# Attention scores contracted over 64 rows of TensorE instead of a zero-padded 128

**Trace summary.** The page is one execution under the profiler, slowest core; times in us unless marked ns, Lnnn a source line. Parts: engine busy times, 40 slices in busy tenths (PEclk is TensorE's granted clock), DMA queues, the critical chain, the costliest instruction groups (busy, mean ns, idle before and its releaser), DMA issues.

```text
span 1031.0 us, 16768 instructions
## 1 busy us (share of the span) xinstructions
PE 928.1 (90%) x3778; PEld 533.3 (52%) x3779; DVE 852.2 (83%) x1941; ACT 662.5 (64%) x1511; POOL 205.4 (20%) x394
## 2 busy tenths in 40 slices
PE   3998899998999999899999999999994888899998
PEld 2643444444444444444444444444443677577777
DVE  7499989998998999899899989989994767466665
ACT  2386677877878777777777768777774556222222
POOL 2000024500222221112222110000000200455553
PEclk9899899999999999999999999999996999899999
DMA  9311111111122211111222111121113444111111
GB/s 323 111 42 41 47 41 42 42 47 42 52 77 78 54 54 57 52 52 57 96 54 57 57 52 41 46 73 52 43 42 93 116 111 110 46 46 43 46 46 39
DMA packets 119898, 67.45 MB, mean 65 GB/s; under 512 B 72224, under 2 KB 113184, under 8 KB 115488
## 3 DMA queue, kind: packets, MB, share of 16 engines
q1 hardware_dynamic: 104224, 53.24, 17.9%
q0 software_dynamic: 4096, 8.40, 3.0%
q10 hardware_dynamic: 11520, 5.25, 1.8%
HBM read 16.52 MB, written 50.33 MB: 65 GB/s over the span
## 4 chain that ended last, share of the span: by engine, by line
PE 63%; issue 12%; DVE 6%; ACT 5%; DMA 1%; DVEq 1%; POOL 0%; ACTq 0%; SPq 0%; POOLq 0%
PE ps L716 33%; PE ps L671 8%; PE ps L836 6%; PE ps L822 5%; PE ps L782 4%; DVE masked L962 3%; PE ps L829 3%; ACT kz L542 2%; ACT ex L598 2%; PE ps L793 2%; PE ps L721 2%; DVE zero_mark L951 1%; PE ps L777 1%; PE ps L788 1%; DVE nmax L962 1%
## 5 line engine op out<-in xcount | busy, mean ns | idle before, releaser
L716 PE MATMUL ps<-qT,kz 128*128 128x512 f32 (+3 forms) x1536 | 573.9, 509 | 47.3 <-DVE nmax L962 31.5
L598 ACT ACTIVATE ex<-masked,nmax 128x512 f32<-128x512 f32 (+7 forms) x512 | 392.3, 768 | 30.2 <-DVE nmax L962 16.4
L716 PEld LDWEIGHTS ps<-qT,kz 128*128 128x128 f32 x1536 | 257.5, 191 | 295.4 <-issue 201.2
L962 DVE CUSTOM_DVE_ANT_0 masked<-ps,zero_mark 128x512 f32<-128x512 f32 (+7 forms) x512 | 370.5, 751 | 7.8 <-DVE zero_mark L951 7.8
L951 DVE TENSOR_SCALAR zero_mark<-ps 128x1024 bf16<-128x1024 f32 (+3 forms) x320 | 299.7, 953 | 56.6 <-PE ps L721 53.3
L450 POOL COPY all_nmax<-nmax 128x16 f32 (+1 forms) x32 | 6.6, 207 | 613.8 <-ACT ex L598 613.8
L721 PE MATMUL ps<-tri_bf,ident_bf 128*128 128x128 bf16 x512 | 112.2, 219 | 0.0
L585 ACT ACTIVATE copied_sc<-ps 128x896 bf16<-128x896 f32 x64 | 51.9, 811 | 88.8 <-PE ps L721 88.8
L542 ACT ACTIVATE kz<-ps 64x1024 f32<-64x1024 f32 x64 | 65.2, 1018 | 58.4 <-PE ps L671 58.1
L598 ACT ACTIVATION_READ_ACCUMULATOR ex<-masked,nmax 128x1 f32 x512 | 96.2, 188 | 0.0
L659 ACT ACTIVATE ex<-ps 128x1024 f32<-128x1024 f32 x32 | 32.8, 1024 | 98.7 <-PE ps L829 98.7
(11 more groups left out here) (114 smaller groups left out, 726.8 us busy)
## 6 DMA issues: line engine op xcount, KB each, us to landing
exps_dram<-ex SPq DMA_DIRECT2D x32, 1024.0 KB, 3.9
routed_dram<-zero_row SPq DMA_DIRECT2D x1, 5120.0 KB, 25.8
xg<-routed_dram SPq DMA_DIRECT2D x80, 64.0 KB, 1.9
expert_out_dram<-qT ACTq DMA_DIRECT2D x80, 64.0 KB, 1.6
x_sb<-x_dram SPq DMA_DIRECT2D x4, 512.0 KB, 5.8
out_dram<-prod SPq DMA_DIRECT2D x32, 64.0 KB, 1.6
gate_up_sb<-gate_up_dram SPq DMA_DIRECT2D x1, 1536.0 KB, 7.4
down_sb<-down_dram SPq DMA_DIRECT2D x1, 1024.0 KB, 9.5
```

The costliest lines, as they stand in the source:

```text
L598: ins = nc.scalar.activation(ex[:, s, h * SEQ + P * i:(h + 1) * SEQ], masked[:, n % MASKED, off:off + width(i)], ACT.Exp, bias=nmax[:, s, ...
L716: nc.tensor.matmul(ps[:, at + lo:at + hi], kz[:, s, h, P * i:P * (i + 1)], qT[:, s, P * i + lo:P * i + hi], start=True, stop=lo > 0)
L962: ins = nc.vector.tensor_tensor_reduce(out=masked[:, n % MASKED, off:off + width(i)], in0=ps[:, slot * 2 * BANK + off:slot * 2 * BANK + of ...
```

**Starting point.**

| | before |
|---|---|
| median of 3 runs | 1028.77 us |
| profiled execution, its own time | 1032.91 us |
| its span | 1031.0 us |
| PE busy | 928.1 us (90%) |
| PEld busy | 533.3 us (52%) |
| DVE busy | 852.2 us (83%) |
| ACT busy | 662.5 us (64%) |
| mean granted clock | 0.977 |

**Task.**

```
xn = layernorm(x)
Q = einsum('bse,ned->nbsd', xn, WQ)          # n = 16 heads, d = 64
K = einsum('bse,ned->nbsd', xn, WK)
scores = einsum('nbsd,nbSd->nbsS', K, Q) / sqrt(64)
scores = triu(scores)
scores = where(scores == 0, finfo.min, scores)
attn = softmax(scores, axis=-1)
v_down = einsum('nbss,nbsd->nbsd', attn, einsum('bse,ned->nbsd', xn, WV_down))
s = xn + mean_n(einsum('nbsd,nde->nbse', v_down, WV_up))
g = silu(top-2-of-16 expert layer(xn))
out = x + s * g
```

**Modification.** K is no longer padded: one copy writes `kT` for both heads. The scores of a head contract the 64 rows that hold it. The triangle is added by two matmuls over the same 64 rows: one with the head's half of the identity and the triangle, one with a swapped pair for the other half. GpSimd builds the swapped constants in place of the zeros of `kz`, and the expert layer's scratch tiles that lay in `kz` move to `kT` and a buffer of their own.

```diff
-        kz = sb("kz", [P, SETS, 2, SEQ])
+        kT = sb("kT", [P, SETS, SEQ])
+        gate_buf = sb("gate_buf", [P, 2, WAYS, INNER])
...
+            step(nc.gpsimd.memset(swapped_ident[:, :], 0.0))
+            step(nc.gpsimd.memset(swapped_tri[:, :], 0.0))
+            for h in range(2):
+                half, base = slice(h * HDIM, (h + 1) * HDIM), (1 - h) * HDIM
+                nc.gpsimd.affine_select(out=swapped_ident[half, :], in_=swapped_ident[half, :], compare_op=ALU.not_equal, fill=1.0,
+                                        base=base, pattern=[[-1, P]], channel_multiplier=1).then_inc(triangles, 1)
+                nc.gpsimd.affine_select(out=swapped_tri[half, :], in_=swapped_tri[half, :], compare_op=ALU.is_ge, fill=NEG,
+                                        base=-base, pattern=[[1, P]], channel_multiplier=-1).then_inc(triangles, 1)
...
-            for h in range(2):
-                other = slice((1 - h) * HDIM, (2 - h) * HDIM)
-                nc.gpsimd.memset(kz[other, :, h, :], 0.0).then_inc(zeros, 1)
...
-                if k == 0:
-                    ins = nc.scalar.activation(qT[:, s, :], src, ACT.Copy)
-                else:
-                    for h in range(2):
-                        d = slice(h * HDIM, (h + 1) * HDIM)
-                        ins = nc.scalar.activation(kz[d, s, h, :], src[d, :], ACT.Copy)
-                ins.then_inc(qk_ready, 1)
+                nc.scalar.activation((qT, kT)[k][:, s, :], src, ACT.Copy).then_inc(qk_ready, 1)
...
-                nc.tensor.matmul(ps[:, at + lo:at + hi], kz[:, s, h, P * i:P * (i + 1)], qT[:, s, P * i + lo:P * i + hi],
+                d = slice(h * HDIM, (h + 1) * HDIM)
+                nc.tensor.matmul(ps[:, at + lo:at + hi], kT[d, s, P * i:P * (i + 1)], qT[d, s, P * i + lo:P * i + hi],
                                  start=True, stop=lo > 0)
...
-            def triangle(slot, off):
-                at = slot * 2 * BANK + off
-                return nc.tensor.matmul(ps[:, at:at + P], ident_bf[:, :], tri_bf[:, :], start=False, stop=True)
+            def triangle(slot, h, off):
+                at, d = slot * 2 * BANK + off, slice(h * HDIM, (h + 1) * HDIM)
+                nc.tensor.matmul(ps[:, at:at + P], ident_bf[d, :], tri_bf[d, :], start=False, stop=False)
+                return nc.tensor.matmul(ps[:, at:at + P], swapped_ident[d, :], swapped_tri[d, :], start=False, stop=True)
...
-                            ins = triangle(slot, off)
+                            ins = triangle(slot, h, off)
```

More of the change, by code:

```diff
@@ L139, in program @@
         tri_bf = sb("tri_bf", [P, P], BF16)
+        swapped_ident = sb("swapped_ident", [P, P], BF16)
+        swapped_tri = sb("swapped_tri", [P, P], BF16)
         earlier_bf = sb("earlier_bf", [P, P], BF16)
@@ L178, in within @@
             return flat[:, start:end].rearrange(f"p ({names}) -> p {names}", **{f"b{k}": n for k, n in enumerate(shape)}), end
[L181 to L184, removed]
+        xgT, end = within(kT, 0, WAYS, P)
+        hT, end = within(kT, end, WAYS, P)
+        th, yv = gate_buf[:, 0, :, :], gate_buf[:, 1, :, :]
         yo, end = within(qT, 0, WAYS, EMB)
@@ L221, in program @@
         out_done = [sem(f"out_done{r}") for r in range(RING)]
-        consts, zeros, zero_row_set, list_zero, hm_zero = sem("consts"), sem("zeros"), sem("zero_row_set"), sem("list_zero"), sem("hm_zero")
-        dve_step, pool_step = sem("dve_step"), sem("pool_step")
+        consts, zero_row_set, list_zero, hm_zero = sem("consts"), sem("zero_row_set"), sem("list_zero"), sem("hm_zero")
+        triangles, dve_step, pool_step = sem("triangles"), sem("dve_step"), sem("pool_step")
         centred, squared, var_ready, std_ready = sem("centred"), sem("squared"), sem("var_ready"), sem("std_ready")
@@ L358, in _ @@
                                     base=0, pattern=[[1, P]], channel_multiplier=-1).then_inc(consts, 1)
+            step(nc.gpsimd.memset(swapped_ident[:, :], 0.0))
[6 more added lines that the diff above has]
+                                        base=-base, pattern=[[1, P]], channel_multiplier=-1).then_inc(triangles, 1)
+                pool.wait_ge(triangles, 2 * (h + 1))
             nc.gpsimd.memset(eps_t[:, :], EPS).then_inc(consts, 1)
@@ L362, in _ @@
             nc.gpsimd.memset(zero_row[:, :], 0.0).then_inc(zero_row_set, 1)
-            pool.wait_ge(zero_row_set, 1)
-            for h in range(2):
-                other = slice((1 - h) * HDIM, (2 - h) * HDIM)
-                nc.gpsimd.memset(kz[other, :, h, :], 0.0).then_inc(zeros, 1)
-                pool.wait_ge(zeros, h + 1)
             nc.gpsimd.iota(iota_tile[:, :], pattern=[[1, FLOW + TURN]], base=-GATE_UP, channel_multiplier=0,
@@ L762, in attn_body @@
                                     scores(slot, h, s, i, off, lo, hi)
-                            ins = triangle(slot, off)
+                            ins = triangle(slot, h, off)
                         ins.then_inc(scores_ready, 1)
             pe.wait_ge(consts, 2)
-            pe.wait_ge(zeros, 2)
+            pe.wait_ge(triangles, 4)
             attn_body(0, True, False)
```

**Effect.** Run time went up by 4.0%.

| | before | after |
|---|---|---|
| median | 1028.54 us (4 runs) | 1070.67 us (4 runs, 1067.55 to 1073.31) |
| ratio to before | | 1.040, 95% interval 1.037 to 1.044 |
| span of the profiled execution | 1031.0 us | 1071.5 us |
| attention, first zero marking to last row maximum | 744.3 us | 786.6 us |
| span less attention | 286.7 us | 284.9 us |

The change made the kernel 42 us slower, all of it in attention. The granted clock is the share of its full 2.4 GHz that TensorE was given. The page after: first the busy rows, in which PE and DVE are slightly less busy in us than before (928.1 and 852.2 us), and the granted clock of TensorE in 40 slices of the span, in tenths (9 is 90% or more).

The account below looks back on a forecast made before the run. The prediction took TensorE and VectorE to bound attention almost together. From 1029 us it took off 14 for the earlier K and added 4 for second triangles and 3 for switches: 1022 us, range 1000 to 1045.

Parts of the forecast that it names:

- What bounds attention: Attention: TensorE (140.73 of 150 us) and VectorE (135.87) bound it almost together; a gain on one is worth at most 14 us in 150.
- The gain from one copy of K in place of two: Start of each attention unit: K ready about 1.0 us earlier, restart 0.64 us earlier, 20 us in all, 14 us counted.
- Overlap of the two halves only at the second triangle: Attention scores: a head's second triangle may run beside the next head's first product, no more; scores keep their full time.
- Second triangles and switches: Attention scores: 512 second triangles, 4 of 31 us on the path; half-to-full-height switches, at most 20 us, 3 us counted.
- a much smaller risk: TensorE in attention: half-height matmuls might lower the granted clock, then 1.00; no size given.
- The strongest way to the other side: Attention: halves never overlap, every switch empties the array, 31 + 20 us against 20 us gain: about 1044 us; slower by over 0.5%: 0.29.

**Why the prediction was wrong.**

**What bounds attention: held.** The forecast had TensorE and VectorE bound attention nearly together, so that the slack of VectorE limits what a quicker TensorE can win. At full clock the changed kernel's TensorE stood idle for 16.9% of the time, against 6.2% before, while VectorE's own work in a unit stayed at 20.3 to 20.7 us.

**The gain from one copy of K in place of two: held where the clock did.** The forecast counted 14 us over 32 units from K ready 1.0 us earlier. The copy is 1.02 us in place of two, TensorE no longer waits for it where a unit begins but 0.35 us for VectorE's row maximum, and a changed unit at a clock of 0.97 took 21.07 us against 22.30 us before. That 1.23 us is more than the 0.44 us a unit of the forecast, and side-by-side scores have a share in it that the runs do not part from the copy's.

**Overlap of the two halves only at the second triangle: wrong.** The forecast had matmuls stay in order, so that the scores of a head keep their full time. The trace shows the next head's first chunk starting with the second chunk of the head before, ahead of that head's triangles: four records of 512 columns in 0.86 us, where four took 1.81 us before. The Trainium skill, "TensorE: Matmul & The Clock Gate", Part 3, says that matmuls on different row groups run concurrently; that agrees. It also says that they start and end in strict program order; here the start times differ from that, and the measurement decides.

**Second triangles and switches: small, as forecast.** The forecast counted 4 us for the second triangle of each head and 3 us for going between half and full height four times a unit. Two triangles start 0.05 us apart (511.89 and 511.94), and the other head's records run beside them. From the last triangle to the next full-height projection it takes 0.26 us (514.64 to 514.90), against a step of 0.06 us before. The Trainium skill, "TensorEngine Tiling (Array Packing)", Key Properties, says that changing the tiling mode drains TensorE; that gap agrees. With every score product done twice, where TensorE never waits, the same step took 0.15 us (504.14 to 504.29), so a switch alone costs about 0.09 us. By that the 128 switches would come to an estimated 12 us if nothing hid them, more than the 3 us counted. Neither is what the change lost by: the units that ran at a clock of 0.97 hold all their second triangles and switches, and were shorter than before.

**The granted clock: the failed step.** The forecast named a lower clock from half-height matmuls as "a much smaller risk", gave it no time and left it out of the sum. It is the main cause of the measured outcome: from 150 to 750 us the clock fell from 1.00 to between 0.81 and 0.86, in stretches at 1.2 GHz in which TensorE is busy all the time (9.80 of 9.80 us) and VectorE waits for it. Two units at the same place of the loop, each 22.30 us before, took 23.64 us at a clock of 0.78 and 21.07 us at 0.97. Of the 27 units behind the first four and ahead of the last, all three at 0.97 or more were quicker than before and all 24 at 0.86 or less were slower, by 1.2 us on average. Over 32 units attention went from 744.3 to 786.6 us, the 42 us that the kernel lost.

Why the clock fell is told less completely. With the triangle alone put back to full height, nothing runs side by side and the kernel took 1420.85 us, at mean clocks of 0.70 to 0.75; in the profiled execution (1493.26 us) TensorE was busy 148 of 150 us with mostly half-height matmuls, and its clock there was 0.62. So a kernel of half-height scores can lose the clock with hardly a wait. With every score product done twice, the scores still half-height but TensorE never idle, the clock was 1.00 from 300 to 750 us, though at 1294.69 us for the doubled work. And with the full-height projections done twice the mean clock rose from 0.850 to 0.923 and the time was 1066.60 us (ratio 1.033 against 1.040), while the same addition cost the kernel before 101 us. Part of that addition goes into time in which TensorE waited anyway, but with it in place two units at the same place of the loop took 21.43 us at a clock of 1.00 and 22.94 us at 0.93. Doing only Q's projection twice raised the clock to 0.885 and won no time (1077.47 us), so a partial lift at best pays for its own work.

The strongest way to the other side that the forecast named, 1044 us from triangles and switches with no overlap at all, was another mechanism: overlap was larger than forecast, not smaller.

What stays open: what the changed kernel would take with its clock held at 1.00 throughout. Every way tried to lift the clock added work. An estimate from the three units near full clock, 1.2 us saved in each of 32, is about 990 us. Nor do the runs part how much of the fall in the changed kernel comes from half-filled rows and how much from TensorE's longer waits; a full-height kernel with as many waits was not tried, nor half-height scores with no switch to full height.

**What to carry to other kernels.**

Zero padding that looks wasted can go together with a clock that stays up (1.00 in attention with it, 0.81 to 0.86 without): before cutting a contraction to half of the rows, ask whether the clock will hold, and read the granted clock of the stage first in the trace after. Two heads on opposite halves do run side by side, but that is worth only the slack of the engine that consumes the scores, and what is won there can be lost with interest when the clock halves. With a full-height matmul between the half-height scores of two heads, nothing ran side by side any more.

**What the runs showed of the hardware.**

- Matmuls on opposite 64 rows started within the same 0.01 us and ran at full speed each, also across items, past other matmuls of the program (two records starting at 512.00, with their triangles at 512.86 and later).
- The granted clock fell to 0.62 in a stretch of 150 us in which TensorE was busy 148.37 us, with half-height matmuls one at a time and full-height triangles between them; a busy engine was not enough to keep it. With half-height scores partly side by side, every product done twice and no wait, it was 1.00.
- Going between half-height and full-height matmuls cost about 0.09 us each time at full clock (a step of 0.15 us in place of 0.06).
- Added full-height matmuls of 3.4 us a unit were free in the changed kernel (ratio to the kernel before 1.033 with them and 1.040 without) and cost 101 us in the kernel before.
